# Graph layer with attention, mixing and experts: the first three gathered groups come as rows of x instead of rows of the projected table

### What is the reference?

```python
def _gat_conv(x, edge_index, W, att_src, att_dst):
    n = x.shape[0]
    loops = jnp.arange(n, dtype=edge_index.dtype)
    src = jnp.concatenate([edge_index[0], loops])
    dst = jnp.concatenate([edge_index[1], loops])
    xp = (x @ W).reshape(n, N_HEADS, HEAD_DIM)
    a_src = jnp.einsum('nhc,hc->nh', xp, att_src)
    a_dst = jnp.einsum('nhc,hc->nh', xp, att_dst)
    e = jax.nn.leaky_relu(a_src[src] + a_dst[dst], NEG_SLOPE)
    e_max = jax.ops.segment_max(e, dst, num_segments=n)
    e_exp = jnp.exp(e - e_max[dst])
    denom = jax.ops.segment_sum(e_exp, dst, num_segments=n)
    alpha = e_exp / denom[dst]
    out = jax.ops.segment_sum(alpha[:, :, None] * xp[src], dst, num_segments=n)
    return out.reshape(n, N_HEADS * HEAD_DIM)
...
xn = _layernorm(x, axis=-1)
x = x + relu(_gat_conv(xn, edge_index, W, att_src, att_dst)) + mix(xn)
x = x + experts(_layernorm(x, axis=-1))
```

### What was edited?

While the first stage ends, GpSimd gathers the 12 tiles of 128 rows of the first three groups out of x (256 floats a row) into a buffer that lives on into `attend`; the issues stand between the memsets of ones, in the places of RAW_PLACES. `attend` begins with turning these 12 tiles on TensorE, copying them on ScalarE, projecting them on TensorE, and scaling them on ScalarE by the reciprocal deviation that VectorE works out, into the ring slots of groups 0 to 2. GpSimd's loop in `attend` begins with group 3. The prelude of each engine comes behind this work, and two of the four first one-hot builds come ahead of it. The buffer is shared with hot_t, hotw, one y, and later with wo.

```diff
--- before.py
+++ after.py
@@ -64,6 +64,9 @@
 ONE = 1
 KP = -(-NB // 2)
 PRE = 4
+RAWG = 3
+NR = RAWG * CH
+RAW_PLACES = (0, 0, 0, 0, 4, 4, 2, 2)
 FIN = KP - PRE
 
 C_ID, C_IOTA, C_VALID, C_BOUND, C_THR, C_W = 0, P, 2 * P, 2 * P + NB, 2 * P + NB + 1, 2 * P + NB + 2
@@ -75,6 +78,11 @@
     shape = list(a.shape)
     shape[axis] = n
     return a.to_broadcast(shape)
+
+
+def gathered(parity, groups):
+
+    return 16 * CH * ((groups + 1 - parity) // 2 - (RAWG + 1 - parity) // 2)
 
 
 def settle(eng, sem):
@@ -124,7 +132,7 @@
         self.bvc = m.sb("bvc", [P, 2])
         self.att = m.sb("att", [P, 2, D])
         self.bnp = m.sb("bnp", [P, 10, 2 * E])
-        self.wcat = m.sb("wcat", [P, 2, AW])
+        self.wcat = K.wcat
         self.first_loaded, self.loaded = m.sem("w_gat_in"), m.sem("w_in")
         self.first_loads = ((self.att[:], io["att"].partition_broadcast(P)), (self.wcat[:, :, 0:RW], io["w_gat"]))
         self.loads = ((self.wqkv[:], io["w_qkv"]), (self.wout[:], io["w_out"]), (self.bvc[:], io["bv_col"]),
@@ -183,6 +191,7 @@
             "consts_in", "first_in", "dst_stored", "table_stored", "bq_stored", "first_sources_in"))
         x_in, xt_in = ([m.sem(f"{n}{q}") for q in range(XB)] for n in ("x_in", "xt_in"))
         rows_in = [m.sem(f"dst_rows{t}") for t in range(VT)]
+        first_sources = m.sem("raw_sources_in")
         (ones_set, rows_set, reached_d, summed, groups_d, gt_d, gidx_d, dch, dst_d, last_d, rel_t, last_t,
          rel_d, lastc_d, wraw_d, wsum_d, wcat_d, stats_d, aggr_d, var_d, std_d, rstd_d, proj_d, rows_d, acc_ones,
          bq_ready, wv_turned, wvt_ready, wvo, bvw, bvr_ready, var_ready, std_ready, qk_ready, qk_summed, wvo_out, wvo_summed,
@@ -216,6 +225,7 @@
                 sp.dma_start(first_i[:], io["firsts"].partition_broadcast(P)).then_inc(first_in, 16)
                 sp.dma_start(K.cst[:], io["cst"]).then_inc(consts_in, 16)
                 sp.dma_start(nv[:], io["visits"].partition_broadcast(P)).then_inc(consts_in, 16)
+                sp.dma_start(K.idx[0][:], io["src"][0]).then_inc(first_sources, 16)
                 for c in range(XB):
                     plain(c)
                     turned(c)
@@ -230,13 +240,13 @@
                         for t in range(VT):
                             sp.wait_ge(rows_in[t], 16)
                             sp.dma_start(dr["dst"][t * P:t * P + rows[t], :], xrows[0:rows[t], t, 0:GE]).then_inc(stored, 16)
-                for k in range(IDX):
+                for k in range(1, IDX):
                     sp.dma_start(K.idx[k][:], io["src"][k]).then_inc(sources, 16)
                 sp.wait_ge(bq_ready, 1)
                 sp.dma_start(dr["bq"].rearrange("(o c) -> o c", o=1), bq[0:1, :]).then_inc(bq_stored, 16)
                 sp.wait_ge(stored, 16 * VT)
                 sp.wait_ge(bq_stored, 16)
-                sp.wait_ge(sources, 16 * IDX)
+                sp.wait_ge(sources, 16 * (IDX - 1))
                 sp.wait_ge(table_stored, 16 * (NI + 1))
 
             @block.gpsimd
@@ -256,8 +266,15 @@
                 for t in range(VT):
                     pool.indirect_dma_start(xrows[0:rows[t], t, 0:GE], None, io["dst"],
                                             bass.IndirectOffsetOnAxis(ap=gidx[0:rows[t], t:t + 1], axis=0)).then_inc(rows_in[t], 16)
-                for lo, hi in parts[1:]:
-                    ones_in(lo, hi)
+                pool.wait_ge(first_sources, 16)
+                done = 0
+                for k, (lo, hi) in enumerate(parts):
+                    if k > 0:
+                        ones_in(lo, hi)
+                    for c in range(done, done + RAW_PLACES[k]):
+                        pool.indirect_dma_start(K.raw(c), None, io["x"],
+                                                bass.IndirectOffsetOnAxis(ap=K.idx[0][:, c:c + 1], axis=0)).then_inc(K.raw_in, 16)
+                    done += RAW_PLACES[k]
 
             @block.tensor
             def _(pe):
@@ -488,7 +505,7 @@
 
                 def words():
                     for k in range(2):
-                        link(dve.tensor_scalar(slot_i[:], grp[0:1, :], 2.0 - k, None, ALU.add))
+                        link(dve.tensor_scalar(slot_i[:], grp[0:1, :], 2.0 - k - 2.0 * ((RAWG + 1 - k) // 2), None, ALU.add))
                         link(dve.tensor_scalar(slot_i[:], slot_i[:], 1, None, ALU.arith_shift_right))
                         link(dve.tensor_scalar(K.need[k][:], slot_i[:], 1.0, 16.0 * CH, ALU.max, ALU.mult))
                     link(dve.tensor_copy(slot_i[:], grp[0:1, :]))
@@ -637,9 +654,13 @@
         idx_in = [m.sem(f"idx_in{k}") for k in range(IDX)]
 
         hot = [m.sb(f"hot{q}", [P, SV, CH, P], BF16) for q in range(2)]
-        hotw = [m.sb(f"hotw{q}", [P, CH, P]) for q in range(2)]
-        hot_t = m.sb("hot_t", [P, SV, CH * P], BF16)
-        y = [m.sb(f"y{q}", [P, CH, RW]) for q in range(2)]
+        turned_size = SV * CH * P // 2
+        assert NR * D == turned_size + 2 * CH * P
+        hot_t = K.late[:, 0:turned_size].bitcast(BF16).rearrange("p (v n) -> p v n", v=SV)
+        hotw = [K.late[:, turned_size + q * CH * P:turned_size + (q + 1) * CH * P].rearrange("p (j n) -> p j n", n=P) for q in range(2)]
+        y1 = m.sb("y1", [P, CH, RW])
+        y = [K.late[:, NR * D:NR * D + CH * RW].rearrange("p (j c) -> p j c", c=RW), y1]
+        raw_turned = y1[:].rearrange("p j c -> p (j c)")[:, 0:CH * D].rearrange("p (b k n) -> p b k n", b=CH, n=P)
         dlist = m.sb("dlist", [HEADS * SV, GE], I32)
         dbig = m.sb("dbig", [HEADS * SV, GE])
         step_ = m.sb("seg_step", [HEADS * SV, GE])
@@ -681,6 +702,14 @@
         bq_in = m.sem("bq_in")
         ps_o = [m.ps(f"ps_o{i}", [P, 2 * CH * P], BF16) for i in range(2)]
         ps_y = [m.ps(f"ps_y{i}", [P, 512]) for i in range(2)]
+        raw_bank_t = [ps_o[i][:].bitcast(F32) for i in range(2)]
+        raw_bank_p = (ps_fml, ps_q, ps_t, ps_y[0])
+        spare = tails[:].rearrange("p a v j h -> p (a v j h)")
+        raw_stats, raw_mv = spare[:, 0:6 * NR].rearrange("p (c s) -> p c s", s=6), spare[:, 6 * NR:8 * NR].rearrange("p (c s) -> p c s", s=2)
+        raw_var, raw_rstd = spare[:, 8 * NR:9 * NR], spare[:, 9 * NR:10 * NR]
+        (raw_turned_d, raw_copied_d, raw_made_d, raw_rows_d, raw_ones_d, raw_stats_d, raw_aggr_d, raw_var_d, raw_std_d,
+         raw_rstd_d) = map(m.sem, ("raw_turned", "raw_turned_copied", "raw_projected", "raw_rows_done", "raw_ones_set", "raw_stats",
+                                   "raw_aggregated", "raw_var", "raw_std", "raw_rstd"))
         got = [m.sem(f"gathered{q}") for q in range(2)]
         settled, settled_act = K.att["settled_a"], K.att["settled_act"]
         dl_in = m.sem("dlist_in")
@@ -753,15 +782,15 @@
                     if o >= IDX:
                         pool.wait_ge(idx_in[o % IDX], 16 * (o // IDX))
                         settle(pool, settled)
-                    for u in range(min(OCT, NG - o * OCT)):
+                    for u in range(RAWG if first else 0, min(OCT, NG - o * OCT)):
                         if u % PACE == 0:
                             free = pool.value_load(K.freed[0:1, bass.ds(o * (OCT // PACE) + u // PACE, 1)],
                                                    min_val=ONE, max_val=ONE + NG + NX)
                             pool.wait_ge(y_d, free)
                             pool.wait_ge(ya_d, free)
                             settle(pool, settled)
-                        if not first or u >= 2:
-                            pool.wait_ge(got[u % 2], 16 * CH * ((o * OCT + u) // 2))
+                        if gathered(u % 2, o * OCT + u) > 0:
+                            pool.wait_ge(got[u % 2], gathered(u % 2, o * OCT + u))
                         for j in range(CH):
                             c = u * CH + j
                             pool.indirect_dma_start(
@@ -770,7 +799,7 @@
                 for o in range(NGP // OCT):
                     octet(o % 2, o, o == 0)
                 for k in range(2):
-                    pool.wait_ge(got[k], 16 * CH * ((NG + 1 - k) // 2))
+                    pool.wait_ge(got[k], gathered(k, NG))
                 for c in K.exp.values():
                     pool.sem_inc(c, ONE)
                 pool.sem_inc(K.exp["hidden_done"], 4)
@@ -808,7 +837,7 @@
                 def sources_in(o):
 
                     for k in range(2):
-                        sp.wait_ge(got[k], 16 * CH * (o - IDX + 1) * OCT // 2)
+                        sp.wait_ge(got[k], gathered(k, (o - IDX + 1) * OCT))
                     sp.dma_start(idx[o % IDX][:], io["src"][o]).then_inc(idx_in[o % IDX], 16)
 
                 def body(q, i, n):
@@ -987,6 +1016,31 @@
                     act.wait_ge(hot_d, ONE + n(4) + 4)
                     act.wait_ge(py_d, ONE + seen(n(1)) + max(v - 1, 0))
                     act.copy(hotw[v % 2][:], hot[q][:, v, :, :]).then_inc(hotw_d, 1)
+                def raw_copy(c):
+                    act.wait_ge(raw_turned_d, c + 1)
```

(83 more changed lines are left out.)

### What did one profiled run look like?

The page is one execution under the profiler, slowest core; times in us unless marked ns, Lnnn a source line. Parts: engine busy times, 40 slices in busy tenths (PEclk is TensorE's granted clock), DMA queues, the critical chain, the costliest instruction groups (busy, mean ns, idle before and its releaser), DMA issues. The chain is left out here.

```text
span 3100.6 us, 61865 instructions
## 1 busy us (share of the span) xinstructions
PE 2725.1 (88%) x18480; PEld 2102.7 (68%) x18480; DVE 2400.3 (77%) x6523; ACT 1558.8 (50%) x4072; POOL 1492.8 (48%) x1580
## 2 busy tenths in 40 slices
PE   7787787778787899998989977778999999999999
PEld 6676676667666777777878866565666666666666
DVE  7486677767687777777777778786888888888865
ACT  3355455545455656665666655554343443434333
POOL 0777777777777777777777777750000000000000
PEclk9788788888888989899999987879999999999999
DMA  9544444444444555555555544434101101010000
GB/s 315 150 121 125 122 125 122 125 122 124 122 119 122 138 141 141 139 141 139 143 143 138 140 123 108 111 104 133 36 12 36 33 28 36 12 36 13 12 12 12
DMA packets 207760, 315.92 MB, mean 102 GB/s; under 512 B 83393, under 2 KB 141762, under 8 KB 207298
## 3 DMA queue, kind: packets, MB, share of 16 engines
q0 software_dynamic: 75360, 212.42, 26.2%
q1 hardware_dynamic: 125250, 92.39, 10.0%
q10 hardware_dynamic: 6816, 7.15, 0.7%
HBM read 279.46 MB, written 26.86 MB: 99 GB/s over the span
## 5 line engine op out<-in xcount | busy, mean ns | idle before, releaser
L767 POOL DMA_INDIRECT xg<-edge_table,idx x1564 | 1487.4, 951 | 510.6 <-issue 499.3
L1084 PE MATMUL ps_y<-y,hotw 128*128 128x260 f32 x3512 | 840.9, 399 | 49.2 <-issue 39.1
L1084 PEld LDWEIGHTS ps_y<-y,hotw 128*128 128x128 f32 x3512 | 674.6, 199 | 192.9 <-issue 58.8
L927 ACT ACTIVATE y<-xg,w 128x65 f32 x1756 | 464.3, 337 | 7.2
L1316 DVE TENSOR_TENSOR y<-xg,ps_v 128x780 f32<-128x780 f32 x439 | 416.9, 960 | 8.6
L989 ACT CAST hotw<-hot 128x512 f32<-128x512 bf16 x439 | 266.2, 621 | 228.7 <-PE ps_y L1084 228.1
L1680 PE MATMUL ps_ye<-wo,xg 128*128 128x256 f32 x1568 | 365.3, 379 | 0.6 <-DVE xg L1991 0.5
L1680 PEld LDWEIGHTS ps_ye<-wo,xg 128*128 128x128 f32 x1568 | 292.2, 190 | 98.4 <-issue 46.6
L1716 PE MATMUL ps_h<-tables,w 128*128 128x448 f32 x832 | 321.2, 539 | 0.0
L876 ACT COPY hot_t<-ps_o 128x1024 bf16<-128x1024 bf16 x220 | 213.4, 1012 | 197.5 <-PE ps_o L1012 195.6
L1783 ACT ACTIVATE tables<-tables,bnb,bns 128x448 f32<-128x448 f32 x208 | 156.5, 760 | 306.2 <-DVE tables L2002 306.2
(11 more groups left out here) (311 smaller groups left out, 3744.3 us busy)
## 6 DMA issues: line engine op xcount, KB each, us to landing
xg<-edge_table,idx POOLq DMA_INDIRECT x1564
mix_rows<-kk SPq DMA_DIRECT2D x49, 257.0 KB
xg<-mix_rows SPq DMA_DIRECT2D x7, 1799.0 KB, 8.5
xb<-in_xt SPq DMA_DIRECT2D x50, 128.0 KB
xnk<-in_x SPq DMA_DIRECT2D x50, 128.0 KB
x<-in_x SPq DMA_DIRECT2D x7, 896.0 KB, 11.2
xt<-in_xt SPq DMA_DIRECT2D x7, 896.0 KB, 13.1
xb<-in_xt SPq DMA_DIRECT2D x24, 256.0 KB
```

The lines of the kernel that those rows point to most:

```text
L767: pool.indirect_dma_start(xg[:, q * OCT + u, j, :], None, dr["table"], bass.IndirectOffsetOnAxis(ap=idx[o % IDX][:, c:c + 1], axis=0)).the ...
L927: mul = act.activation(y[v % 2][:, YV, at], xg[:, bass.ds(slot[v], 1), YV, at].rearrange("p o c -> p (o c)"), ACT.Copy, scale=w[:, v * CH ...
L1084: mm = pe.matmul(ps_y[v % 2][:, 0:RW], hotw[v % 2][:, j, :], y[v % 2][:, j, :], start=(j == 0), stop=(j == CH - 1))
```

### What were the times without the change?

| | before |
|---|---|
| median of 3 runs | 3105.41 us |
| the profiled execution | 3102.44 us |
| its span | 3100.6 us |
| PE busy | 2725.1 us (88%) |
| DVE busy | 2400.3 us (77%) |
| ACT busy | 1558.8 us (50%) |
| POOL busy | 1492.8 us (48%) |
| gathers on POOL | 1564, mean 951 ns |
| mean granted TensorE clock, of full speed | 0.906 |

### What was predicted before the run?

GpSimd's gathers were taken to bound the attention stage; the 15 us saved go into waiting at group 16, whose y slips 17 us against 13.7 us of slack, about 3 us late: 3108 us, between 3099 and 3116 us.

### Faster or slower?

Run time stayed within half a per cent, up by 0.30%.

The changed kernel takes 3114.76 us (median of 20 runs, 3104.60 to 3117.35) against 3104.12 us before (20 runs, 3101.51 to 3107.83). The ratio is 1.0030, 95% interval 1.0024 to 1.0037: 10.6 us slower. In a second set of runs it is 3111.58 against 3104.53 us, ratio 1.0025 (1.0015 to 1.0035). The profiled execution of the changed kernel has a span of 3109.7 us, 9.1 us more than before.

A forecast was written before the change was run, and what follows sets the result against it.

The forecast's parts named there:

- Gathers set the pace, 15.0 us for twelve: Attention stage: GpSimd's gathers, 1.25 us apiece, bound it; twelve fewer save 15.0 us if GpSimd never stops.
- GpSimd stops at group 16 until the late y: Ring slot of group 0: GpSimd stands from 144.5 to 161 us and issues group 16 about 3 us later than before.
- The first stage 2 us longer, because four gathers hold up a memset of ones and the store behind it: End of the first stage: four gathers (5 us) behind the memset at 65.6 us delay the next memset; 2 us later.
- The first bias of the prelude 17 us later, and step 0's y with it: Start of attention: the first bias, at 82.6 us before, moves by about 17 us, and step 0's y to 161 us.
- The sum of 15 us: Tile work ahead of the prelude: some 4 us of VectorE statistics, then some 11 us of ScalarE copies and scalings.
- From there on it runs at its old pace: Attention after group 16: GpSimd keeps its old pace with slack enough, so the experts start about 3 us late.
- The other side: Group 16: y slip by only 6 us, it goes 8 us earlier, kernel 3098 us; faster by over 0.2% had chance 0.13.

### Why was the prediction right, and why it was too small?

**The main cause.** The twelve gathers taken out of GpSimd's run are worth 15.0 us, and GpSimd gives all of it back in one wait of 15.6 us at group 16, the first group that reuses a slot of the ring: the work on the twelve tiles stands ahead of the y that frees this slot. With the prelude shortened so that this y comes before GpSimd needs the slot, all work kept, the changed kernel went from 10.6 us above the kernel before (7.1 in the second set) to 9.1 us below it; the same shortening of the kernel before changed nothing (0.7 us). What is left as a loss is a first stage that ends 4.0 us later, of which GpSimd's first gather sees 3.0 us (4.2 us in the second profile), and longer pauses of GpSimd late in the stage.

**The number.** The forecast was 3108 us, some 3 us above the kernel before, with a range of 3099 to 3116 us and a chance of 0.27 for slower by over 0.2%. The measured 3114.76 us is 0.3% slower and near the upper end of the range. The direction was right; the loss is 10.6 us where some 3 were forecast. At group 16 the forecast was only 0.6 us short, so nearly all of the shortfall lies behind it.

**Gathers set the pace, 15.0 us for twelve: right.** With only the twelve gathers taken out, and ones put into the slots they would fill, the kernel was 9.8 us faster; in its profile group 16 was 13.2 us earlier, after a stop of 2.6 us at it.

**GpSimd stops at group 16 until the late y: right.** It was forecast from 144.5 to 161 us, with group 16 some 3 us later than before. Measured: from 145.3 to 161.2 us, and 3.6 us later.

**The first stage 2 us longer, because four gathers hold up a memset of ones and the store behind it: too small, and by another path.** The hold-up of the memset was 1.8 us as forecast (71.01 against 69.19 us), but the stage ended 4.0 us later (VectorE's first instruction at 80.00 against 76.01 us). GpSimd has four more gathers behind that memset, ends them at 76.0 us and its drain at 78.9 us, and so comes to the barrier 1.5 us after SyncE, which waits for the table's stores. Its next gather was 3.0 us late. Without the gathers of rows of x the stage's first gather started at 76.6 us, 4.5 us earlier than with them and without the tile work (81.1 us), and the two kernels were 9.8 and 4.4 us below the kernel before.

**The first bias of the prelude 17 us later, and step 0's y with it: nearly right, in part by luck.** The bias was 18.9 us late: 4.0 us from the first stage, where 2 were forecast, and 14.9 us behind it, where 15 were. The sum of 15 us took the tile work alone. In the trace the tiles end 16.0 us into the stage and the bias follows 5.5 us later, since ScalarE's 4.0 us for the slot words, which had been hidden behind the loads, now stand behind the tiles; the whole path took 21.5 us in place of 6.6. The prelude then closed up by 2.4 us, and the second y came 16.5 us later (160.34 against 143.83 us). The errors nearly cancel.

**"From there on it runs at its old pace": the step that failed.** In the trace another 4.3 us are lost between group 16 and the last gather, 3.5 of them in GpSimd's pauses, stops of 2.4 us or more after every 112 gathers; in the changed kernel's second profile it is 2.5 and 2.3 us. Each pause comes after a fixed count of gathers, so taking gathers out moves it in the steps, and it is 0.6 us longer on average where the DMA share is 0.45 or more. The kernel with nothing changed but twelve gathers fewer and the moved buffers lost 5.3 us of its lead in this stretch too, some 5 of them in the pauses, so this loss comes without any work on tiles. That other traffic lengthens a pause rests on this association alone. Nor are the pauses all: with one group as rows of x instead of three, 4.8 us were lost in this stretch and 0.1 of them in the pauses, against the profile of the kernel before from another set of runs, and that is not explained. Of the 10.6 us of the medians, the profile's span shows 9.1; the last 1.2 of those come behind the last gather, 0.4 in the stage's final steps and 0.8 in the experts, and are left open.

**The other side.** A slip of the y by 6 us only, with a faster kernel, was given as the way to be wrong. It exists: with one group gathered as rows of x instead of three, the y slipped by 3.9 us, inside the slack, and the kernel was 6.2 us faster than before.

### What carries over to other kernels?

When a producer runs ahead through a ring, its head start is bounded by the first slot that must come back. Work taken from the producer is a gain only as far as that slot's consumer has slack. Here the y ended 13.7 us before the gather that needs its slot, and 12.9 us of that were usable, as the gather starts 0.8 us after the y ends when it has to wait for it. GpSimd came 11.9 us earlier (15.0 less the later start of the stage), so that 1 us was left, and the y came 16.5 us later: the stop of 15.6 us. Beyond that 1 us, every microsecond put ahead of the consumer was a microsecond lost. Take the change in the dose that fits the slack, or move other work out of the consumer's way first; both turned this loss into a gain.

### What did the hardware show that was not expected?

GpSimd's run of indirect DMAs pauses for 2.4 us in place of 0.3 us at the 113th gather boundary of the stage and every 112 after it, in all eight profiles and with 0, 4 or 12 gathers of other rows ahead of the stage. At a DMA share of 0.45 or more the pause was 3.09 us on average and up to 4.5 us. The thirteen pauses cost 28 to 34 us of the kernel's 3100, and where they fall depends on how many gathers were issued before, so a change in that number can move the time by a few microseconds with no wait for another engine to show for it. What causes the pauses is open.

A run of gathers also holds the end of a stage. With twelve gathers at its end GpSimd's drain was over 2.8 us after the last gather (78.9 against 76.0 us), and 2.9 to 3.4 us after it in the three other profiles with them; without them it was over before the last store of the table had been waited for.

The kernel before had medians of 3104.1, 3107.9 and 3104.5 us in the three sets of runs. The spread is a third of the effect of the change, so medians were compared within a set only. The profiles come from several chips, and the gathers of three of them (two pairs in the prelude, one group, and tile work left out, each of the changed kernel) take 2 to 4 ns more apiece than those of the kernel before, 3 to 6 us over the stage. A difference of that size between two profiles proves nothing by itself.
